# One core: ScalarE's and TensorE's orders rewritten around the carries of a spiking scan, one chunk kept dense, mask loads moved

## The chip, the cores and the metric

The kernel runs on one core of one Trainium2 chip. The metric is the device time of one execution in microseconds (us). All arithmetic is fp32, apart from masks and step marks.

## What is computed

The reference, cut to what matters. `x` is (2, 2048, 512): two batches of 2048 rows. First each element of a row integrates its rate in steps of time (axis 1), four substeps a step, and a spike is added to `x`; then a linear-time form of attention is added: the query of a head is one vector per batch, so that every row gets the same attention output.

```python
# layer 0: rates = relu(x) * 0.001, over the sequence
for _ in range(4):
    voltage = voltage + rate_t
    spikes = floor(voltage)
    voltage = voltage - spikes
x = x + all_spikes / 0.001
# layer 1: 16 heads of 32
a = einsum('bhe,bhse->bhs', tp, q)        # tp = cond @ Wt.T
qmod = einsum('bhs,bhse->bhe', a, q)      # one query per head
scores = qmod . k / sqrt(32); mask; softmax over s; o = scores . v
x = x + o @ Wo.T                          # the same row for each t
```

## The kernel before, in words

**Tiling.** A batch is 4 chunks of 512 rows; k = 0 to 7 numbers the chunks of both batches. A chunk has 4 groups of 128 channels. A unit u is one group of one chunk, channels on the partitions and time along the free axis; there are 32 units, and a pair (`PAIR`) is two of them. VectorE goes through 16 halves h = 0 to 15, one pair each; half h works on chunk h // 2.

**A half on VectorE** (`half`). Two scans (L829, 128x1024: each row's rate twice, 512 rows) give the voltage path without a reset. Counting the steps at or above 1 (L835) gives the place of the spike (L867). GpSimd gathers the `x` of that place from DRAM by an indirect DMA (`fetch`, L577). In the half after it, VectorE turns that into a rate (L873, after the gather has landed), goes through four substeps on 128x2 tiles (L894 to L910), and sets the start of what is left of the chunk (L935, L943). The rates before the spike were zeroed by L860.

**Carry.** ScalarE sums these late rates (`carry`, L647, two activations over 128x2056) into `vend`, the voltage with which the same group's next chunk starts. So the first scan of half h+2 waits for the first activation of carry(h), and carry(h) waits for L943 in half h+1. The last chunk of a batch (k = 3 and 7) has no carry. Each engine runs its instructions in the order in which they are written; there is no scheduler.

**Spiked x.** The spike is put into the copy of `x` in the output tensor in DRAM: SP writes the loaded chunk out (`keep_x`), GpSimd writes two spiked values (`put`, L588), and SP loads the chunk back (`load_x1`). TensorE turns it by transposes (`turn_x1`), and ScalarE evicts these into `xT` (`turn_evict`, L617). Only the last chunk of all (k = 7) is kept "dense": VectorE marks the step in a row of 0 and 1 (`mark_step`, L844), and adds mark times spike to `xT` (`add_spikes`, L953); ScalarE has copied `xT` from the same PSUM tile as the rates (L638), and TensorE turns the result back into `xn` (`last_back`).

**Loads and rates.** TensorE transposes the loaded `x` into `pin` (`pair_in`), and ScalarE makes the rates of a unit out of it (`pair_evict`, L632) into a ring of 8. Four weights come through the staging slot and are transposed through `pbk` (`weight`, `weight_evict`).

**Attention.** Per chunk: `back_A` (L250), `A_evict` (L666, L670), with a transpose by TensorE between them (`turn_A`), `back_Y` (L257). After the fourth chunk of a batch: `mid_y`, `mid_w` (which ends in the scores, L285), `mid_exp`, `mid_sum` (L293, the weighted sum), `mid_tot`, `mid_z`, then the output row (`pe_row_parts` L1296, `row_sum` L1304). VectorE's parts of it for batch 0 stand between the halves (`early`, `between`). The masks (4 loads of 1 MB, `load_mask`) take the place of the rate ring, and VectorE casts them (`convert_masks`, L1030) for a check that all rows of the mask are alike. Last, GpSimd adds the output row to batch 0 (L549), VectorE and GpSimd to batch 1 (L1135), and SP writes out.

**What sets the order.** Four lists written out by hand: SP's transfers, each behind `gathered(h)` (the rate of half h has been read, L873); ScalarE's list from L735 on; TensorE's from L1310 on; VectorE's halves.

## Time and profile before

| | us |
|---|---|
| median of 3 runs (lowest, highest) | 273.18 (271.26, 275.99) |
| the profiled execution | 274.58 |
| its span, first to last instruction | 272.9 |
| busy: VectorE, TensorE, GpSimd, ScalarE | 191.9, 153.7, 138.0, 123.8 |
| mean granted TensorE clock, share of full speed | 0.724 |

1.68 us of the profiled execution lie around its span. No engine is busy throughout: VectorE, the busiest, 70% of the span. In the 40 slices of the page TensorE's clock goes between 0.5 and full speed, and is at full speed from about 216 to 256 us.

### The profile page before, as it was taken

Reading aid. Unit: us, or ns where it says so; the run is one execution under the profiler, and the core shown is the slowest. Engines: PE = TensorE matmul, PEld = TensorE weight load, DVE = VectorE, ACT = ScalarE, POOL = GpSimd, SP = SyncE. Lnnn points to the kernel's source line nnn. Section 1 sums busy time; section 2 is a strip of 40 time slices with the busy share of each in tenths; the row PEclk is TensorE's granted clock in tenths of the full one; section 3 lists DMA queues with packets and bytes.
Section 4 is the critical chain, followed back from the end, with each engine's and each line's share of the span. In section 5 each row is a group of like instructions: output and inputs, shape, how many; then the busy total and the mean of one; then the engine's idle time right before and its main releaser. Section 6 shows DMA issues by size and latency. Waiting matters only on the chain.

```text
span 272.9 us, 3535 instructions
## 1 busy us (share of the span) xinstructions
PE 153.7 (56%) x1128; PEld 99.3 (36%) x1128; DVE 191.9 (70%) x474; ACT 123.8 (45%) x181; POOL 138.0 (51%) x147
## 2 busy tenths in 40 slices
PE   3389429507364751760867497306943876989500
PEld 2279429505243331440635125202323634335200
DVE  1969393699997696999859791899429477842630
ACT  3431937345894580485354905982171334122100
POOL 6071406037779576586672854057601319960330
PEclk9999955557975555795555559755795799999955
DMA  5809063085464844714544081210006932652194
GB/s 151 311 0 299 11 185 126 10 298 146 171 183 153 275 154 154 245 65 165 140 171 154 0 257 52 95 64 0 0 2 229 418 135 77 232 217 93 75 377 170
DMA packets 22967, 41.34 MB, mean 152 GB/s; under 512 B 2776, under 2 KB 5024, under 8 KB 22432
## 3 DMA queue, kind: packets, MB, share of 16 engines
q1 hardware_dynamic: 21024, 41.03, 43.6%
q0 software_dynamic: 1920, 0.03, 0.5%
q8 instruction: 10, 0.16, 0.3%
q14 instruction: 13, 0.11, 0.1%
HBM read 25.32 MB, written 15.74 MB: 150 GB/s over the span
## 4 chain that ended last, share of the span: by engine, by line
PE 24%; issue 20%; DMA 15%; DVE 15%; POOL 11%; ACT 10%; SPq 1%; POOLq 1%; DVEq 0%; ACTq 0%
POOL xn L549 9%; DVE arena L829 7%; PE pbk L239 5%; DMA xn<-out_dram 4%; ACT arena L647 4%; DMA xT<-in_L_cond_Wt_dram 4%; DMA out_dram<-xstar,place 3%; PE pM L1322 3%; PE pM L1333 2%; PE pAP L250 2%; DMA xn<-in_x_dram 2%; DVE arena L835 2%; PE pS L285 2%; PE pin L239 2%; ACT arena L632 2%
## 5 line engine op out<-in xcount | busy, mean ns | idle before, releaser
L577 POOL DMA_INDIRECT xstar<-in_x_dram,place x32 | 40.8, 1276 | 69.9 <-DVE place L867 65.0
L829 DVE TENSOR_TENSOR_SCAN arena<-arena,vend 128x1024 f32<-128x1024 f32 x24 | 56.4, 2351 | 26.6 <-issue 26.2
L647 ACT ACTIVATE arena<-arena 128x2056 uint8<-128x2056 f32 x24 | 46.0, 1917 | 12.3 <-DVE arena L943 11.2
L588 POOL DMA_INDIRECT out_dram<-xstar,place x28 | 47.2, 1685 | 8.5 <-issue 8.5
L632 ACT ACTIVATE arena<-pin 128x1024 f32<-128x1024 f32 x32 | 31.4, 1024 | 21.0 <-PE pin L239 20.9
L239 PE MATMUL pbk<-ident,xn 128*128 128x128 f32 x112 | 21.9, 364 | 33.3 <-DMA xn<-out_dram 32.5
L239 PE MATMUL pin<-ident,xn 128*128 128x128 f32 x128 | 28.3, 387 | 18.9 <-ACT arena L632 7.3
L549 POOL TENSOR_TENSOR xn<-xn,arena 128x512 f32<-128x512 f32 x21 | 24.9, 1221 | 22.5 <-ACT arena L726 22.5
L617 ACT COPY xT<-pbk 128x512 f32<-128x512 f32 x32 | 18.1, 586 | 36.4 <-PE pbk L239 36.3
L239 PEld LDWEIGHTS pbk<-ident,xn 128*128 128x128 f32 x112 | 17.5, 188 | 38.6 <-DMA xn<-out_dram 33.7
L239 PEld LDWEIGHTS pin<-ident,xn 128*128 128x128 f32 x128 | 21.8, 201 | 25.9 <-issue 15.1
L853 DVE SCALAR_TENSOR_TENSOR arena<-arena,cnt 128x513 f32<-128x513 f16 x32 | 24.0, 752 | 0.0
L563 POOL COPY arena<-vend 128x1 f32<-128x1 f32 x24 | 13.6, 589 | 18.7 <-ACT arena L647 18.7
L829 DVE TENSOR_TENSOR_SCAN arena<-arena,vinit 128x1024 f32<-128x1024 f32 x8 | 18.7, 2346 | 4.2 <-ACT arena L632 4.2
L835 DVE TENSOR_SCALAR_CACHE_REDUCE arena<-arena 128x512 f32<-128x512 f32 x32 | 21.7, 679 | 0.0
L239 PE MATMUL pbk<-ident,xT 128*128 128x128 f32 x80 | 14.9, 346 | 10.2 <-DMA xT<-in_L_cond_Wt_dram 5.0
L860 DVE SCALAR_TENSOR_TENSOR arena<-arena,cnt 128x512 f32<-128x512 f16 x24 | 16.9, 748 | 0.0
L239 PEld LDWEIGHTS pbk<-ident,xT 128*128 128x128 f32 x80 | 12.0, 179 | 13.3 <-issue 6.4
L257 PE MATMUL pY<-xn,A_sb 128*32 128x512 f32 x64 | 11.1, 774 | 3.6 <-ACT A_sb L670 2.1
L250 PE MATMUL pAP<-xT,U 128*32 128x128 f32 x256 | 10.3, 311 | 4.7 <-ACT xT L617 4.7
L873 DVE TENSOR_SCALAR rstar<-xstar 128x2 f32<-128x2 f32 x16 | 2.5, 156 | 12.1 <-DMA xstar<-in_x_dram,place 12.1
L904 DVE SCALAR_TENSOR_TENSOR nvlt<-vpre 128x2 f32<-128x2 f32 x64 | 9.8, 153 | 1.0 <-DVE vpre L894 0.3
(144 smaller groups left out, 232.0 us busy)
## 6 DMA issues: line engine op xcount, KB each, us to landing
out_dram<-xn SPq DMA_DIRECT2D x11, 1024.0 KB, 5.3
xn<-in_x_dram SPq DMA_DIRECT2D x7, 1024.0 KB, 6.2
xn<-out_dram SPq DMA_DIRECT2D x7, 1024.0 KB, 5.3
arena<-in_mask_SxS_bk_dram SPq DMA_DIRECT2D x4, 1024.0 KB, 10.4
out_dram<-xn SPq DMA_DIRECT2D x7, 512.0 KB, 4.9
xn<-in_x_dram SPq DMA_DIRECT2D x4, 256.0 KB, 3.8
xT<-in_L_cond_Wt_dram SPq DMA_DIRECT2D x1, 1024.0 KB, 10.0
xT<-in_L_cond_Wq_dram SPq DMA_DIRECT2D x1, 1024.0 KB, 7.4
```

The costliest lines, as they stand in the source:

```text
L239: last = nc.tensor.transpose(dst[:, i * P:(i + 1) * P], s, ident[:, :])
L250: last = nc.tensor.matmul(pAP[slab(t), 0:P], U[:, g, b, :], xT[:, slot, g, t * P:(t + 1) * P], start=(g == 0), stop=(g == G - 1))
L549: nc.gpsimd.tensor_tensor(xn[:, b * NT + t, :], xn[:, b * NT + t, :], orow, ALU.add).then_inc(s_add, 1)
L577: nc.gpsimd.indirect_dma_start(xstar[:, u:u + 1], None, x_flat, bass.IndirectOffsetOnAxis(ap=place[:, u:u + 1], axis=0), element_offset=ch ...
L588: nc.gpsimd.indirect_dma_start(out_flat, bass.IndirectOffsetOnAxis(ap=place[:, u:u + 1], axis=0), xstar[:, u:u + 1], None, element_offset= ...
L617: nc.scalar.copy(dst, pbk[use % 2][:, :]).then_inc(s_bkout, 1)
L632: nc.scalar.activation(rate_of(u).rearrange("p (n two) -> p n two", two=2), pin[u % 2][:, :].unsqueeze(2).to_broadcast([P, CHUNK, 2]), ACT ...
L647: nc.scalar.activation(spilt, rest_of(u).unsqueeze(2).to_broadcast([P, CHUNK + 2, SUB]), ACT.Copy, accum_out=vend[:, u // G, u % G:u % G + ...
L829: nc.vector.tensor_tensor_scan(path[:, u % 2, 2:PATH], rate_of(u), rate_of(u), begin, ALU.add, ALU.add).then_inc(s_path, 1)
L835: nc.vector.tensor_scalar(path[:, u % 2, 2:PATH:2], path[:, u % 2, 3:PATH:2], 1.0, None, ALU.is_ge, ALU.add, accum_out=steps_of(u)).then_i ...
L853: nc.vector.scalar_tensor_tensor(path[:, u % 2, 0:PATH:2], left[:, 0:CHUNK + 1], steps_of(u), path[:, u % 2, 1:PATH:2], ALU.is_equal, ALU. ...
L860: nc.vector.scalar_tensor_tensor(rate_of(u)[:, 1::2], left[:, 0:CHUNK], steps_of(u), rate_of(u)[:, 0::2], ALU.is_lt, ALU.mult).then_inc(s_ ...
```

## The change

- ScalarE's list: pairs 2 and 3 are evicted ahead of the first weight; `A_evict` is taken out of `turn_evict` and stands behind the next carry; for batch 1 the carries 11 to 13 stand ahead of `turn_evict(4)`, `turn_evict(5)` and more; `mid_w` is cut in two.
- TensorE's list follows: pairs 2 and 3 ahead of the first weight; `turned_products` is written out; the last transposed weight goes ahead of chunk 2; `mid_w` and `mid_exp` are cut in two, with `pair_in(14)`, `pair_in(15)` and `turn_x1(4)` put ahead of parts of them.
- Chunk 3 is kept dense as chunk 7 is: `scattered(k)` gives way to `carried(k)`. So SP writes and loads it no more, GpSimd makes 4 writes fewer, VectorE has 4 marks and 4 additions more, ScalarE 4 copies more. `last_back` becomes `dense_products(k)`.
- SP: `load_mask(1)` to `(3)` wait for the gather of the last half; `load_mask(0)` goes ahead of the last `load_x1`.
- VectorE: `mid_q`, `mid_scores` and `mid_share` of batch 0 one half earlier; `time_products` one later; `mid_o(0)` behind the last spikes and the first two casts.
- GpSimd: `fill(1)` at h = 15. `ps_mcol` moves from `pAP` to `pM`.

```diff
-        def scattered(k):
-
-            return k < B * NC - 1
+        def dense(u):
+
+            k = u // G
+            assert not carried(k)
+            return k // NC * G + u % G + 1
...
                 load_x(1, 0)
-                keep_x(0, 3)
-                gathered(6)
                 sp.wait_ge(s_bk, USE_WV + G)
                 sp.dma_start(wstage, w_rows(wo)).then_inc(s_wo, 16)
+                gathered(6)
                 load_x1(0, 2)
+                load_x(1, 1)
                 gathered(7)
-                load_x(1, 1)
                 keep_x(1, 0)
-                gathered(8)
-                load_x1(0, 3)
...
                 load_mask(0)
+                load_x1(1, 2)
+                gathered(15)
+                sp.wait_ge(s_path, UNITS)
                 load_mask(1)
-                sp.wait_ge(s_path, UNITS - 2)
                 load_mask(2)
-                sp.wait_ge(s_path, UNITS)
                 load_mask(3)
...
-                        if not scattered(k):
+                        if not carried(k):
                             if g == 0:
-                                act.wait_ge(s_sp, 1)
+                                if k == SLOTS - 3:
+                                    act.wait_ge(s_tp, 1)
+                                else:
+                                    act.wait_ge(s_sp, 1)
                             nc.scalar.copy(xT[:, k % SLOTS, g, :], pin[u % 2][:, :]).then_inc(s_xT, 1)
...
                 turn_evict(0)
                 carry(3)
+                A_evict(0, 0)
...
                 carry(8)
-                turn_evict(3)
                 mid_y_rows(0)
-                carry(9)
                 mid_y_cols(0)
                 mid_y_heads(0)
+                carry(9)
                 pair_evict(12)
                 pair_evict(13)
+                mid_w(0)
+                mid_w_cols(0)
                 carry(10)
-                mid_w(0)
+                pair_evict(14)
+                carry(11)
                 turn_evict(4)
-                carry(11)
-                pair_evict(14)
+                mid_exp(0)
+                A_evict(1, 0)
+                mid_part(0)
+                carry(12)
                 pair_evict(15)
-                carry(12)
-                mid_exp(0)
-                mid_part(0)
-                turn_evict(5)
                 carry(13)
                 mid_z_rows(0)
+                turn_evict(5)
+                A_evict(1, 1)
...
-                    if not scattered(h // HALVES):
+                    if not carried(h // HALVES):
                         mark_step(u)
                         mark_step(u + 1)
-                        if not scattered((h - 1) // HALVES):
-                            add_spikes(u - 2)
-                            add_spikes(u - 1)
+                    if h and not carried((h - 1) // HALVES):
+                        add_spikes(u - 2)
+                        add_spikes(u - 1)
...
                 convert_masks(0)
+                mid_o(0)
                 convert_masks(1)
...
                 mid_w(0)
-                turned_products(4)
                 pair_in(14)
+                mid_scores(0)
                 pair_in(15)
+                turn_x1(4)
+                mid_top(0)
+                back_A(4)
                 mid_exp(0)
+                turn_A(4)
                 back_Y(4)
                 mid_sum(0)
-                turned_products(5)
+                mid_tot(0)
+                turn_x1(5)
+                back_A(5)
+                turn_A(5)
```

ScalarE around carry(3) and carry(4). Before: carry(2), four evictions of the turned chunk 0, its `A`, carry(3), the rates of pairs 6 and 7, the third weight, carry(4).

```order
L647 ACTIVATE arena,vend<-arena 128x2056 x2
L617 COPY xT<-pbk 128x512 x4
L666 COPY A_rows<-pAP 128x128
L670 COPY A_sb<-pAP 128x128
L647 ACTIVATE arena,vend<-arena 128x2056 x2
L632 ACTIVATE arena<-pin 128x1024 x4
L617 COPY wvT<-pbk 128x512 x4
L647 ACTIVATE arena,vend<-arena 128x2056 x2
```

After, from behind carry(3) on to carry(4):

```order
L665 COPY A_rows<-pAP 128x128
L669 COPY A_sb<-pAP 128x128
L631 ACTIVATE arena<-pin 128x1024
L640 COPY xT<-pin 128x512
L631 ACTIVATE arena<-pin 128x1024
L640 COPY xT<-pin 128x512
L631 ACTIVATE arena<-pin 128x1024
L640 COPY xT<-pin 128x512
L631 ACTIVATE arena<-pin 128x1024
L640 COPY xT<-pin 128x512
L616 COPY wvT<-pbk 128x512 x4
L649 ACTIVATE arena,vend<-arena 128x2056 x2
```

The two rows of `A` stand behind carry(3) instead of ahead of it, and each rate has a copy into `xT` behind it; all of it stands ahead of carry(4).

ScalarE from carry(10) to carry(11), before (L690 and L692 are `mid_w`):

```order
L647 ACTIVATE arena,vend<-arena 128x2056 x2
L690 ACTIVATE rows<-pY 128x512
L692 COPY w_sb<-pS 128x4x16
L617 COPY xT<-pbk 128x512 x4
L666 COPY A_rows<-pAP 128x128
L670 COPY A_sb<-pAP 128x128
L647 ACTIVATE arena,vend<-arena 128x2056 x2
```

After, from the parts of `mid_w` (L689, L693) on:

```order
L689 ACTIVATE rows<-pY 128x512
L693 COPY w_sb<-pS 128x4x16
L649 ACTIVATE arena,vend<-arena 128x2056 x2
L631 ACTIVATE arena<-pin 128x1024
L640 COPY xT<-pin 128x512
L631 ACTIVATE arena<-pin 128x1024
L640 COPY xT<-pin 128x512
L649 ACTIVATE arena,vend<-arena 128x2056 x2
```

`mid_w` has moved ahead of carry(10). Between carry(10) and carry(11) stand two rates with their copies instead of `mid_w`, four evictions and `A`.

VectorE at its end, before: second path value and marks of half 15, additions of the pair before, `mid_o(0)` (L1069, L1070), then the rate of the last gather.

```order
L853 SCALAR_TENSOR_TENSOR arena,vprev<-arena,cnt 128x513
L844 TENSOR_SCALAR arena<-arena,cnt 128x514 x2
L953 SCALAR_TENSOR_TENSOR xT<-arena,spk,xT 128x512 x2
L1069 TENSOR_TENSOR qsel<-pM,headmask 128x128
L1070 TENSOR_REDUCE ocol<-qsel 128x4
L873 TENSOR_SCALAR rstar<-xstar 128x2
L894 TENSOR_TENSOR vpre<-vprev,rstar 128x2
```

After, from the spike of the last half on:

```order
L932 TENSOR_SCALAR spk<-vpre 128x2
L968 SCALAR_TENSOR_TENSOR xT<-arena,spk,xT 128x512 x2
L1045 CAST arena<-arena 128x2048 x2
L1084 TENSOR_TENSOR qsel<-pM,headmask 128x128
L1085 TENSOR_REDUCE ocol<-qsel 128x4
L1045 CAST arena<-arena 128x2048 x4
```

`mid_o(0)` (L1084, L1085) stands behind the last gather, the last additions and two casts of masks.

## Rows read from the trace of the kernel before

**Rows 1.** Waits (engine, line, releaser: us in total, times, longest).

```profile
DVE arena L829 <- issue: 26.2, 6, 8.8
...
DVE rstar L873 <- DMA xstar<-in_x_dram,place: 12.1, 6, 4.7
```

**Rows 2.** Timeline of VectorE, from half 4 to half 5 (start, duration, engine, line, operation).

```profile
60.66 2.35 DVE L829 TENSOR_TENSOR_SCAN arena<-arena,vend 128x1024 f32<-128x1024 f32 x1
...
68.95 0.17 DVE L943 SCALAR_TENSOR_TENSOR arena<-nvlt,arena 128x2 f32<-128x2 f32 x1
...
71.25 2.35 DVE L829 TENSOR_TENSOR_SCAN arena<-arena,vend 128x1024 f32<-128x1024 f32 x1
```

**Rows 3.** Timeline of VectorE: halves 2 and 15 start, and what half 2 ends with.

```profile
32.60 2.35 DVE L829 TENSOR_TENSOR_SCAN arena<-arena,vend 128x1024 f32<-128x1024 f32 x1 [4.24 <-issue]
...
49.87 0.29 DVE L1022 COPY U<-pM 128x128 f32<-128x128 f32 x1 [6.47 <-PE pM L1333]
...
202.80 2.35 DVE L829 TENSOR_TENSOR_SCAN arena<-arena,vend 128x1024 f32<-128x1024 f32 x1 [8.78 <-issue]
```

**Rows 4.** Timeline of ScalarE: rates, carries, the exponential and its share.

```profile
42.39 1.94 ACT L632 ACTIVATE arena<-pin 128x1024 f32<-128x1024 f32 x2 [4.66 <-PE pin L239]
...
75.29 2.02 ACT L632 ACTIVATE arena<-pin 128x1024 f32<-128x1024 f32 x2 [0.21 <-PE pin L239]
...
79.81 1.92 ACT L647 ACTIVATE arena<-arena 128x2056 uint8<-128x2056 f32 x1
...
92.11 0.27 ACT L666 COPY A_rows<-pAP 128x128 f32<-128x128 f32 x1 [2.05 <-PE pAP L250]
...
174.33 0.58 ACT L638 COPY xT<-pin 128x512 f32<-128x512 f32 x1
...
184.02 0.71 ACT L697 ACTIVATE arena<-arena,nmx 128x512 f32<-128x512 f32 x1
...
190.20 0.26 ACT L704 ACTIVATE part<-pAP,mx 128x1 f32<-128x1 f32 x1 [3.60 <-PE pAP L1268]
196.25 1.07 ACT L617 COPY xT<-pbk 128x512 f32<-128x512 f32 x2 [5.78 <-PE pbk L239]
...
200.70 1.92 ACT L647 ACTIVATE arena<-arena 128x2056 uint8<-128x2056 f32 x1
```

**Rows 5.** DMA issues, part 6 of the page (KB each, us to landing).

```profile
xn<-in_x_dram SPq DMA_DIRECT2D x7, 1024.0 KB, 6.2
```

**Rows 6.** Timeline of TensorE: products at either clock, and the last starts.

```profile
95.12 1.97 PE L239 MATMUL pin<-ident,xn 128*128 128x128 f32 x8
...
158.23 6.10 PE L285 MATMUL pS<-xT,w_sb 128*32 128x512 f32 x32 [0.30 <-ACT w_sb L692]
...
208.91 1.92 PE L264 MATMUL pM<-comb,rows 128*128 128x32 f32 x8 [6.68 <-DVE comb L1064]
...
220.26 1.04 PE L1296 MATMUL pS<-woT,ocol 128*32 128x512 f32 x8
...
223.06 1.08 PE L250 MATMUL pAP<-xT,U 128*32 128x128 f32 x32
...
235.59 3.64 PE L285 MATMUL pS<-xT,w_sb 128*32 128x512 f32 x32
```

**Rows 7.** Timeline of VectorE: marks, additions, last gather and casts.

```profile
211.93 0.89 DVE L844 TENSOR_SCALAR arena<-arena,cnt 128x514 uint8<-128x514 f16 x2
212.72 1.41 DVE L953 SCALAR_TENSOR_TENSOR xT<-arena,spk,xT 128x512 f32<-128x512 uint8 x2
...
219.37 0.17 DVE L873 TENSOR_SCALAR rstar<-xstar 128x2 f32<-128x2 f32 x1 [4.71 <-DMA xstar<-in_x_dram,place]
...
222.85 7.29 DVE L1030 CAST arena<-arena 128x2048 f16<-128x2048 uint16 x6
```

**Rows 8.** Stretches: us; busy us of PE, PEld, DVE, ACT, POOL; clock, DMA share, GB/s.

```profile
208.00:214.00 6.00, 4.40 (x43) 3.70 (x44) 5.86 (x22) 0.48 (x2) 2.57 (x3) 0.50 1.02 395
...
222.00:256.00 34.00, 30.41 (x297) 15.51 (x297) 19.61 (x32) 9.04 (x23) 19.67 (x16) 1.00 0.34 125
```

117 lines of the change are left out of this document (63 added, 54 removed).

## The prediction

> **Method.** A starting time s(h) of a half is that of its first scan. I follow s(h) from half 2 to half 15 through the changed orders, then the way from half 15 to the last dense chunk, then the tail. Times are on the scale of the profiled span, 272.9 us. About 2% is what a measurement of this kernel can tell from no change.
>
> **What bounds the kernel now.** First the shares of the page, then the waits, then VectorE's timeline, then what ScalarE did ahead of each late start. VectorE is the busiest engine and still idles 30%. Its largest wait stands ahead of the scans, 26.2 us in six places, and the releaser is only "issue"; the second is for the gather, 12.1 us in six places [rows 1]. An undisturbed half takes 71.25 - 60.66 = 10.6 us, and the carry fits into it exactly: its start value is ready at 68.95 + 0.17, that is +8.5, and one activation takes 202.80 - 200.70 = 2.1 [rows 2 to 4]. So s(h+1) is never under s(h) + 10.6 inside a batch, and each us that ScalarE comes late to a carry is one us of the kernel. From half 2 to 15 the trace has 202.80 - 32.60 = 170.2 us, 13 x 10.6 would be 137.8: 32 us are waits [rows 2, 3]. Behind 223.06, when TensorE starts the last dense chunk, come 272.9 - 223.06 = 49.8 us of one chain at full clock [rows 6, 8].
>
> **Start.** Before, carry(0) stood behind the rates of pair 2, which waited for the first weight. Its start value is as early as ever, 26.2 (half 1 itself is not touched). It now can start there: one activation to 28.3, VectorE free at about 28.5. s(2) = 28.5 instead of 32.60 [rows 3].
>
> **Half 3.** The next x is asked for 2.4 us into half 2 and takes 6.2 [rows 5]: before 41.2, now 37.1. The two rates behind it ended at 42.39 + 1.94 = 44.3, 3.1 behind the landing [rows 4]; now 40.2. carry(1) behind them: 42.3 = s(3). The products for U ended at 49.87, 8.7 behind the landing [rows 3], now 45.8, and are read only at the end of half 3: that wait of 6.5 goes, the one for x stays (3.2 us above 10.6). s(4) = 53.1 with the copy of U, s(5) = 63.7.
>
> **Half 6, where some of it is given back.** carry(3) starts at 63.7 - 10.6 + 8.5 = 61.6 and takes 4.2, to 65.8. Only then comes A of chunk 0; from such an A to the end of the next first transposes it was (95.12 + 1.0) - 92.11 = 4.0 [rows 4, 6]. Four rates at 0.9, each with its copy at 0.58 less overlap, are 1.4 a unit, 5.6 in all; before, the same stretch was without copies. Then the third weight: from the last rate to carry(4) it was 79.81 - 77.31 = 2.5 with its transposes ahead, here 3.2, since TensorE fills only behind the last unit [rows 4]. 65.8 + 4.0 + 5.6 + 3.2 = 78.6, one activation, and s(6) = 80.9 against the 74.3 of the undisturbed period. Of the gain 1.0 is left here (before, s(6) was 10.7 behind 71.25).
>
> **Halves 7 to 10.** Dense chunk 3 costs VectorE four marks (0.89 for two) and four additions (1.41 for two) [rows 7]: 4.6 us in all. The two marks in half 6 lie under the carry; half 7 has no late rates to zero, so it is 9.2 + 0.9 + 1.4 = 11.5; half 8 is 10.6 + 1.4 = 12.0. s(7) = 91.5, s(8) = 103.0, s(9) = 115.0. carry(8) may start at 123.5. ScalarE has by then the turned chunk 2, four rates and the four evictions of dense chunk 3 behind it; I take it to fit at full clock (free at 121 to 122) and to be 3 to 4 us late at half clock. s(10) = 125.6, s(11) = 136.5 with `mid_q`. What the dense chunk removes (a write, four scattered values and a load of 1 MB) waited for nothing that VectorE needs; its worth is that Y, and so the scores, come earlier.
>
> **Halves 12 to 15.** Ahead of carry(10) now stand four rates (4.2), `mid_w`'s product and its transposes behind two fills: carry(9) ends at 138.3, the rates at 142.5, the product takes about 2 at half clock, and its eviction, the transposes and theirs 2.6 (estimates from the 1.0 of four transposes at that clock, [rows 6]). ScalarE is free at about 147.1 against 145.0: s(12) = 149.2. The scores (6.10 at half clock [rows 6]) end at 153, under the rates of pair 14, so carry(11) is in time: s(13) = 149.2 + 10.6 + 1.6 (`mid_scores`) = 161.4. From the end of carry(11), 161.9, ScalarE has four evictions and A (200.70 - 196.25 = 4.4), and exponential to share (190.20 + 0.26 - 184.02 = 6.4) [rows 4], 0.5 more at half clock: carry(12) starts at 173.2, 2.7 late. s(14) = 175.3. Pair 15 (2.8) fits ahead of carry(13): s(15) = 185.9. Of the waits for gathers, the packed halves now meet those that late carries hid. Before, they were 12.1 us in six places, the first in half 1; a part of it lies under the waits that stay. Bounds 0 and 8; I take 2.1, near the 1 to 1.6 that one such wait costs: s(15) = 188.0, 14.8 earlier.
>
> **From half 15 to the last dense chunk.** Two ways, and the later one counts. ScalarE and TensorE: carry(13) ends 2.0 behind s(15); then `mid_z_rows` 0.6, four evictions, A, its transpose and Y of chunk 5, which stood ahead of carry(13) before (at full clock 4.4 for evictions and A [rows 4], 1.8 for Y and hand-overs, 6.2; at half clock 8.6, with A, Y and transposes about 0.9, 0.9 and 0.6 longer), and the stretch from `mid_z` to the last dense chunk, 223.06 - 208.91 = 14.15 [rows 6]. Together 25.3 (22.9 at full clock). VectorE: the last gather is read 219.37 - 202.80 = 16.6 behind s(15) [rows 3, 7], additions end and casts begin 3.5 later, two casts 2.4, `mid_o(0)` 0.6, then from row parts to the dense chunk 223.06 - 220.26 = 2.8 [rows 6, 7], 26.0 with 0.1 for the semaphore. With three masks behind the gather it may come up to 1.9 earlier, so 24.1 to 26.0. I take 25.3. Before it was 223.06 - 202.80 = 20.3: 5.0 are given back, and `mid_o(0)` behind the casts is what keeps VectorE's way from being shorter.
>
> For the masks the row is this: in the 6 us around the last gather's issue the DMA engines were busy throughout at 395 GB/s [rows 8], and the gather kept VectorE waiting 4.71 us, its longest [rows 7]. The Trainium skill ("Trainium Kernel Development and Optimization", Key Constraints) says that transfers issued by SyncE and GpSimd run on the same 16 DMA engines and interleave; by that rule the gather wins all it can, VectorE's way is the 24.1, and the other way decides, which leaves the sum as it is.
>
> **Tail.** 49.8 as before, if the clock is up. Masks 1 to 3 have over 9 us until the first sums of them. Dense chunk at 188.0 + 25.3 = 213.3; span 213.3 + 49.8 = 263.1; 1.7 around it: 264.8. The profiled execution before was 274.58 and the median 273.18, 0.5% less, so on the scale of the median 263.4 us, 3.6% faster.
>
> **Rivals.** (a) *The gather takes the carry's place.* Six or seven halves run at 10.6 to 12 us, where the gather is ready no earlier than it is read. For: 12.1 us of such waits stand in a trace that has few packed halves [rows 1]. Against: halves 4 and 5 ran undisturbed [rows 2]. Price 8 instead of 2.1: 269.3 us. (b) *Better than the sum.* TensorE at full clock where I have taken half (3 us in halves 12 to 14, 2.4 in the last way): 258 us. For: new work is put ahead of its waits. Against: full clock in halves 8 to 14 of before is seldom. (c) *Slower: the clock in the tail.* `row parts` of batch 0 now wait for the last gather and two casts. If TensorE idles there, and stays at half clock for the tail, the scores alone cost 6.10 - 3.64 = 2.5 more [rows 6]. At the same ratio, 1.68, its 30.4 busy us of the tail would be 20.7 more; those of the mask check and fillers are off the chain, and evictions hide some: I take 13 us, between 2.5 and 20.7. For: after 6.7 us of idling ahead of 208.91 the clock was 0.50 until 214 [rows 6, 8]. Against: from 222 to 256 TensorE is busy 30.4 of 34 us and stays at 1.00 [rows 8], and short products of the mask check are written into its gaps. It ends above before as soon as more than three quarters of the tail run at half clock: 276.4 us. The Trainium skill ("TensorE: Matmul & The Clock Gate", HAM oscillation) says that a wait of TensorE in mid-kernel throws the clock back and the next burst starts slow; by that rule the first products of the tail pay, not all. (d) *It doesn't do what it says*: A and weights still stand ahead of carries (half 6), and the dense chunk's evictions delay carry(8) at half clock: 4 us less gain, 267.4; this is inside the main case's spread.
>
> **Chances.** The sum with (d) as its edge 0.55, its own range 259 to 268; (a) 0.20, which falls within 2%; (b) 0.15; (c) 0.07; a rest of 0.03. The main case falls within 2% of before (above 267.7) in a small part, none slower. Faster by over 2%: 0.72; within 2%: 0.21; slower: 0.07. The range goes from halfway into (b) to just beyond (a), 257 to 271.
>
> **What would show it.** Right: s(2) near 28.5, s(3) near 42, no wait of VectorE for U; a wait of some 6 us ahead of half 6; s(15) between 184 and 192; ScalarE going from carry(13) straight to four evictions; the last dense chunk about 25 us behind s(15), about 50 ahead of the end. Wrong: VectorE's wait for gathers above 15 us in total (a); a mean clock in the last 50 us well under 1.00 (c); a late carry(8) (d); TensorE waiting for `mid_o(0)` over 3 us (my two ways wrongly weighed).

## The result: 5.0% faster, and the profile after

The changed kernel takes 258.56 us (median of 4 runs, 257.35 to 260.26), the kernel before 272.89 on the same chip (median of 4): ratio 0.9498 [0.9413, 0.9584], 14.3 us less. The profiled execution took 259.26 us with a span of 257.5. I had said 263.4 us, with a range of 257 to 271. Executions over 1.5% above the fastest of the same kernel are slow ones: the ratios leave them out, and where one of a run's four is such, the time given for that run below is the median of the other three.

The page after: busy time and instructions of each engine, the granted clock in 40 slices, and the issues of the masks.

```profile
PE 142.7 (55%) x1128; PEld 94.7 (37%) x1128; DVE 191.0 (74%) x480; ACT 125.1 (49%) x185; POOL 133.3 (52%) x143
...
PEclk9997555557577759799657798696577799999955
...
arena<-in_mask_SxS_bk_dram SPq DMA_DIRECT2D x4, 1024.0 KB, 6.0
```

VectorE does as much as before (191.0 us against 191.9) in 15.4 us less span. TensorE's clock goes up and down as before until it stays at full speed from slice 33 to 38, about 206 to 245 us. A mask now lands in 6.0 us instead of 10.4. The waits after (columns as in [rows 1]):

```profile
DVE arena L839 <- issue: 11.2, 5, 6.4
...
DVE rstar L885 <- DMA xstar<-in_x_dram,place: 9.5, 4, 3.8
```

The wait ahead of the scans fell from 26.2 us to 11.2, the one for gathers from 12.1 to 9.5 [rows 1]. VectorE's timeline after (start, duration, engine, line, operation, idle time before it and who ended it): the scans that start halves 2, 3, 4, 6, 8, 14 and 15, and between them the copy of U and the gathers of halves 7 and 15.

```profile
27.97 2.35 DVE L839 TENSOR_TENSOR_SCAN arena<-arena,vend 128x1024 f32<-128x1024 f32 x1
...
42.75 2.35 DVE L839 TENSOR_TENSOR_SCAN arena<-arena,vend 128x1024 f32<-128x1024 f32 x1 [2.89 <-issue]
...
53.16 0.29 DVE L1037 COPY U<-pM 128x128 f32<-128x128 f32 x1
53.36 2.35 DVE L839 TENSOR_TENSOR_SCAN arena<-arena,vend 128x1024 f32<-128x1024 f32 x1
...
80.86 2.35 DVE L839 TENSOR_TENSOR_SCAN arena<-arena,vend 128x1024 f32<-128x1024 f32 x1 [6.39 <-issue]
...
102.27 2.35 DVE L839 TENSOR_TENSOR_SCAN arena<-arena,vinit 128x1024 f32<-128x1024 f32 x1
107.14 0.17 DVE L885 TENSOR_SCALAR rstar<-xstar 128x2 f32<-128x2 f32 x1 [2.53 <-DMA xstar<-in_x_dram,place]
...
171.91 2.35 DVE L839 TENSOR_TENSOR_SCAN arena<-arena,vend 128x1024 f32<-128x1024 f32 x1
...
182.48 2.35 DVE L839 TENSOR_TENSOR_SCAN arena<-arena,vend 128x1024 f32<-128x1024 f32 x1 [0.62 <-issue]
...
197.60 0.17 DVE L885 TENSOR_SCALAR rstar<-xstar 128x2 f32<-128x2 f32 x1 [3.82 <-DMA xstar<-in_x_dram,place]
```

Half 2 starts 4.6 us earlier than in [rows 3], the copy of U has no wait (it had 6.47), and half 15 starts at 182.48 instead of 202.80. But the longest wait left, 6.39, stands ahead of half 6. Read this way, the first scans of the halves and the last dense chunk give the account of the change (us):

| start of | half 2 | 5 | 6 | 10 | 12 | 13 | 14 | 15 | dense chunk | end |
|---|---|---|---|---|---|---|---|---|---|---|
| before | 32.6 | 71.2 | 81.9 | 127.7 | 154.3 | 171.5 | 183.5 | 202.8 | 223.1 | 272.9 |
| forecast | 28.5 | 63.7 | 80.9 | 125.6 | 149.2 | 161.4 | 175.3 | 188.0 | 213.3 | 263.1 |
| after | 28.0 | 63.9 | 80.9 | 126.7 | 148.5 | 160.9 | 171.9 | 182.5 | 208.5 | 257.5 |
| after is earlier by | 4.6 | 7.3 | 1.0 | 1.0 | 5.8 | 10.6 | 11.6 | 20.3 | 14.6 | 15.4 |

The 7.3 us that the first halves gain are down to 1.0 at half 6. Nearly all that is left at the end comes between halves 10 and 15; 5.7 of it are given back ahead of the last dense chunk. ScalarE's timeline around carries 4, 10 and 12 tells why (L649 is the carry; the first rows are `A` of chunk 0, the first rate and the third weight):

```profile
65.87 0.25 ACT L665 COPY A_rows<-pAP 128x128 f32<-128x128 f32 x1
...
70.01 1.02 ACT L631 ACTIVATE arena<-pin 128x1024 f32<-128x1024 f32 x1 [3.07 <-PE pin L241]
...
75.54 1.17 ACT L616 COPY wvT<-pbk 128x512 f32<-128x512 f32 x2
...
78.76 1.92 ACT L649 ACTIVATE arena<-arena 128x2056 uint8<-128x2056 f32 x1
...
146.25 0.21 ACT L693 COPY w_sb<-pS 128x64 f32<-128x64 f32 x1 [1.40 <-PE pS L241]
146.36 1.92 ACT L649 ACTIVATE arena<-arena 128x2056 uint8<-128x2056 f32 x1
...
161.04 1.06 ACT L616 COPY xT<-pbk 128x512 f32<-128x512 f32 x2
...
169.62 0.26 ACT L705 ACTIVATE part<-pM,mx 128x1 f32<-128x1 f32 x1 [1.46 <-PE pM L1278]
169.81 1.92 ACT L649 ACTIVATE arena<-arena 128x2056 uint8<-128x2056 f32 x1
```

carry(4) starts at 78.76 directly behind the weight. VectorE had made its start value at 72.4, 8.5 into half 5 (63.95) as in [rows 2]: 6.4 us late, VectorE's 6.39. carry(12) starts 0.2 behind the part of `mid_part(0)` at 169.62, and VectorE has hardly a gap ahead of half 14. TensorE's timeline over the same stretch and up to the tail:

```profile
168.21 1.07 PE L259 MATMUL pY<-xn,A_sb 128*32 128x512 f32 x8 [0.36 <-ACT A_sb L669]
...
169.51 3.64 PE L295 MATMUL pS<-xn,pT 128*32 128x512 f32 x32
...
185.51 1.97 PE L241 MATMUL pbk<-ident,xn 128*128 128x128 f32 x8 [11.11 <-ACT xT L616]
...
197.45 3.82 PE L241 MATMUL pbk<-ident,xn 128*128 128x128 f32 x16 [2.24 <-DMA xn<-out_dram]
...
204.77 1.07 PE L259 MATMUL pY<-xn,A_sb 128*32 128x512 f32 x8 [0.35 <-ACT A_sb L669]
205.65 1.04 PE L1306 MATMUL pS<-woT,ocol 128*32 128x512 f32 x8
207.40 1.12 PE L1314 MATMUL pS<-pT,same 128*128 128x512 f32 x2 [0.70 <-ACT pT L721]
208.45 1.08 PE L252 MATMUL pAP<-xT,U 128*32 128x128 f32 x32
...
220.98 3.64 PE L287 MATMUL pS<-xT,w_sb 128*32 128x512 f32 x32
```

The products of 168.21 (Y of chunk 4) and 169.51 (the weighted sum) run at full clock, 1.07 and 3.64 us; at half clock eight products of Y take 1.93 (run 9 below), and 32 as in the weighted sum 6.10 [rows 6]. After 11.11 us of idling the eight transposes at 185.51 take 1.97, at half clock, and the sixteen at 197.45 take 3.82. In the tail the scores are at 3.64 again. The chain that ended last, where it passes into that stretch (start, duration, what held it):

```profile
182.71 2.96 POOL out_dram L587
...
185.97 5.97 DMA out_dram<-xstar,place
191.95 5.46 DMA xn<-out_dram
```

From 182.71 to 201.3 it is, in this execution, not VectorE: the last spiked values are written (issued at 185.97, landed 5.97 later), the chunk is loaded (5.46), and TensorE turns it in the 3.82 us shown above. `A`, Y (204.77), row parts (205.65) and `row_sum` (207.40) follow close on each other, then the dense chunk. (Behind `row_sum` the recorded chain goes on with GpSimd's additions and a gap of 14.91 us; that the dense chunk follows `row_sum` is read from TensorE's timeline.)

### The profile page after: what moved, and what is told of

Read it like the earlier page. It is cut to its first block, busy times and chain, and to the rows that moved or that the text cites. A ratio compares the mean times of both kernels' runs of the same rounds, so it can differ in the third digit from the quotient of the medians.

```text
span 257.5 us, 3542 instructions
## 1 busy us (share of the span) xinstructions
PE 142.7 (55%) x1128; PEld 94.7 (37%) x1128; DVE 191.0 (74%) x480; ACT 125.1 (49%) x185; POOL 133.3 (52%) x143
## 4 chain that ended last, share of the span: by engine, by line
DVE 32%; issue 23%; DMA 14%; POOL 10%; ACT 8%; PE 8%; POOLq 1%; DVEq 0%; SPq 0%; ACTq 0%
DVE arena L839 15%; POOL xn L548 8%; DVE arena L845 6%; DMA xstar<-in_x_dram,place 6%; ACT arena L649 4%; DMA xn<-in_x_dram 4%; PE pin L241 3%; ACT arena L631 3%; DVE arena L872 3%; DMA out_dram<-xstar,place 2%; DMA xn<-out_dram 2%; DVE nvlt L916 2%; DVE vpre L922 2%; PE pbk L241 1%; PE pY L259 1%
## 5 line engine op out<-in xcount | busy, mean ns | idle before, releaser
L839 DVE TENSOR_TENSOR_SCAN arena<-arena,vend 128x1024 f32<-128x1024 f32 x24 | 56.4, 2350 | 11.4 <-issue 11.2
L649 ACT ACTIVATE arena<-arena 128x2056 uint8<-128x2056 f32 x24 | 46.0, 1917 | 30.4 <-DVE arena L958 29.3
L587 POOL DMA_INDIRECT out_dram<-xstar,place x24 | 50.9, 2123 | 7.3 <-issue 7.3
L548 POOL TENSOR_TENSOR xn<-xn,arena 128x512 f32<-128x512 f32 x21 | 23.0, 1132 | 29.6 <-ACT arena L727 29.6
L241 PE MATMUL pin<-ident,xn 128*128 128x128 f32 x128 | 26.5, 369 | 20.5 <-DMA xn<-in_x_dram 9.3
L241 PE MATMUL pbk<-ident,xT 128*128 128x128 f32 x96 | 17.1, 332 | 9.4 <-DMA xT<-in_L_cond_Wq_dram 5.5
L616 ACT COPY xT<-pbk 128x512 f32<-128x512 f32 x28 | 15.9, 586 | 11.1 <-PE pbk L241 11.1
L241 PEld LDWEIGHTS pbk<-ident,xT 128*128 128x128 f32 x96 | 13.5, 170 | 11.9 <-DMA xT<-in_L_cond_Wq_dram 5.6
L872 DVE SCALAR_TENSOR_TENSOR arena<-arena,cnt 128x512 f32<-128x512 f16 x24 | 16.9, 747 | 0.0
L252 PE MATMUL pAP<-xT,U 128*32 128x128 f32 x256 | 12.2, 354 | 5.0 <-ACT xT L616 3.8
L562 POOL COPY arena<-vend 128x1 f32<-128x1 f32 x24 | 9.6, 429 | 7.4 <-ACT arena L649 7.4
L252 PEld LDWEIGHTS pAP<-xT,U 128*32 128x32 f32 x256 | 9.4, 146 | 8.9 <-ACT xT L616 6.2
L1223 PE MATMUL pAP<-ident,A_rows 128*128 128x128 f32 x8 | 2.8, 356 | 14.0 <-ACT A_rows L665 14.0
```

What stands on the lines that cost most here:

```text
L241: last = nc.tensor.transpose(dst[:, i * P:(i + 1) * P], s, ident[:, :])
L252: last = nc.tensor.matmul(pAP[slab(t), 0:P], U[:, g, b, :], xT[:, slot, g, t * P:(t + 1) * P], start=(g == 0), stop=(g == G - 1))
L548: nc.gpsimd.tensor_tensor(xn[:, b * NT + t, :], xn[:, b * NT + t, :], orow, ALU.add).then_inc(s_add, 1)
L587: nc.gpsimd.indirect_dma_start(out_flat, bass.IndirectOffsetOnAxis(ap=place[:, u:u + 1], axis=0), xstar[:, u:u + 1], None, element_offset= ...
L616: nc.scalar.copy(dst, pbk[use % 2][:, :]).then_inc(s_bkout, 1)
L649: nc.scalar.activation(spilt, rest_of(u).unsqueeze(2).to_broadcast([P, CHUNK + 2, SUB]), ACT.Copy, accum_out=vend[:, u // G, u % G:u % G + ...
```

## The experiments

Three theories stand in the expectations. O (order): each us by which ScalarE is late for a carry is a us of the kernel, if no later wait swallows it; so the gain is made of parts that can be undone one by one. L: the way from half 15 to the dense chunk is set by the last write, load and turned chunk, not by `mid_o(0)` behind the casts, as I had written. N: what goes earlier there only changes places, as the work has to be done in any case. Every kernel is the changed one with one edit. All were timed in 3 rounds beside the kernel before on the same chip. The kernel before took 269.56 us on the chip of the first four, 272.73 on that of the next four, 270.8 on that of the last four (medians of all seven executions), and the changed kernel itself has ratio 0.9498 on one chip and 0.9617 [0.9543, 0.9691] on another; the two intervals overlap. So I compare within a chip where I can, and take nothing under 1 point for shown. Of these three chips only that of the last four ran the changed kernel itself. On the other two its place is taken by run 1 and by runs 6 and 7, and that their edits change nothing rests on ratios from different chips and on their traces.

**1. Masks as before** (and the last `load_x1` ahead of them).

```diff
                 gathered(14)
+                load_x1(1, 2)
...
                 load_mask(0)
-                load_x1(1, 2)
-                gathered(15)
-                sp.wait_ge(s_path, UNITS)
                 load_mask(1)
+                sp.wait_ge(s_path, UNITS - 2)
                 load_mask(2)
+                sp.wait_ge(s_path, UNITS)
                 load_mask(3)
```

> The changed kernel (258.6 us) with only the mask loads put back: two masks are asked for as soon as the last carry is done, the third two units before the end, all behind the last load of spiked x. Theory G (the last gather and VectorE's way set the last dense chunk): masks of 3 to 4 MB slow the last gather by 1 to 2 us, so about 260 us. Rival L (the last load of spiked x sets it, VectorE's way has 2 to 3 us to spare): the write ahead of that load lands sooner, since no mask is in front of it, and the time is 257 to 258.5 us.

257.81 us, ratio 0.9573 [0.9493, 0.9653]. The last gather is read 198.50 - 182.02 = 16.5 us behind half 15, with the masks moved it is 15.1; the dense chunk starts 25.5 behind it, with them moved 26.0. The gather wins its 1.4 us, and the end doesn't move: another chain decides. The move of the masks is worth nothing that I can measure. This kernel is the control of the next three.

**2. Pairs 2 and 3 behind the first weight again**, TensorE's list to match.

```diff
                 pair_evict(1)
+                weight_evict(wtT, USE_WT)
                 pair_evict(2)
                 pair_evict(3)
-                weight_evict(wtT, USE_WT)
```

> The changed kernel with only pairs 2 and 3 put back behind the first weight, on ScalarE and TensorE. Theory O (each us that a carry comes late is a us of the kernel): half 2 starts at 32.6 instead of 28.0, all later halves by 4.6 us later, 263.2 us. Rival S (the wait of 6.4 us ahead of half 6 absorbs it, since a weight's DMA or other transfers set it): no more than 1 us, 259.6 us at most.

260.31 us, ratio 0.9689 [0.961, 0.9768]: 2.5 us above the control. The intervals of the two ratios overlap, but the shortest execution here, 259.57 us, is longer than the control's longest, 258.70. The trace is of the longest of the four, 265.29. Half 2 starts at 31.70, and everything up to half 10 comes 3.7 to 3.9 us later than in run 1 (half 5 67.6 against 63.9, half 6 83.7 against 80.0, half 10 129.6 against 125.8); at half 15 it is 3.0. The long wait ahead of half 6 hides none of it, as what makes that wait (`A`, rates, weight) starts behind carry(3) itself and moves along.

**3. U read one half earlier, as before.**

```diff
-                    elif h == 3:
+                    elif h == 2:
                         time_products()
```

> The changed kernel with only VectorE's copy of U put back to the end of half 2. Theory O: the products of U end at 46.2, VectorE waits for them and starts half 3 there instead of at 42.8; 3.7 us later, 262.3 us. Rival S (later waits absorb it): within 1 us, 259.6 us at most.

261.33 us, ratio 0.9691 [0.9606, 0.9777]: 3.5 above the control. VectorE's timeline of this kernel, the copy of U and the first scan of half 3:

```profile
46.04 0.29 DVE L1037 COPY U<-pM 128x128 f32<-128x128 f32 x1 [7.30 <-PE pM L1343]
46.24 2.34 DVE L839 TENSOR_TENSOR_SCAN arena<-arena,vend 128x1024 f32<-128x1024 f32 x1
```

VectorE stands 7.30 us for the products, and half 3 starts at 46.24 instead of 42.75. The carry was ready; the copy ahead of the scan was in its way. Half 10 comes at 129.4, 3.6 later than in run 1. Runs 2 and 3 bring back a wait each, in different engines, at much the same price.

The same trace holds something that nobody put in, the start of half 14:

```profile
175.75 2.35 DVE L839 TENSOR_TENSOR_SCAN arena<-arena,vend 128x1024 f32<-128x1024 f32 x1 [1.79 <-ACT arena L649]
```

With the same lists as the changed kernel, TensorE's granted clock was 0.50 from 163 to 174 here, where the changed kernel had 0.55 from 164 to 166 and 1.00 from 166 to 170. The part of `mid_part(0)` came 10.4 us behind the end of carry(11) instead of 8.6, and carry(12) made VectorE wait 1.79 us. So the step from half 13 to 14 took 12.8 us instead of 11.0.

**4. Batch 1's order as before**: carries 11 to 13 behind turned chunks, `mid_w` behind carry(10), carry(9) ahead of two parts of `mid_y`, VectorE's parts one half later, TensorE to match. The diff shows ScalarE's list.

```diff
                 pair_evict(13)
+                carry(10)
                 mid_w(0)
                 mid_w_cols(0)
-                carry(10)
-                pair_evict(14)
-                carry(11)
                 turn_evict(4)
-                mid_exp(0)
                 A_evict(1, 0)
-                mid_part(0)
-                carry(12)
+                carry(11)
+                pair_evict(14)
                 pair_evict(15)
-                carry(13)
-                mid_z_rows(0)
+                carry(12)
+                mid_exp(0)
+                mid_part(0)
                 turn_evict(5)
                 A_evict(1, 1)
+                carry(13)
+                mid_z_rows(0)
```

> The changed kernel with the orders of ScalarE, TensorE and VectorE's parts of the attention put back from carry 9 on to the last turned chunk; chunk 3 stays dense and the early part stays as changed. Theory O: from half 10 to half 15 the kernel before took 75.1 us and the changed one 55.7; with the scores' products earlier by the dense chunk, 12 to 17 us of this come back, less up to 5 of the last stretch, which gets shorter again: 266 to 272 us. Rival D (most of the gain is the dense chunk's, which brings Y and the scores forward): under 263 us.

272.28 us, ratio 1.0106 [1.0017, 1.0194]: 14.5 above the control, as slow as the kernel before. ScalarE's timeline of this kernel, the evictions of the turned chunk 5 and carry(13) behind them:

```profile
190.76 1.07 ACT L616 COPY xT<-pbk 128x512 f32<-128x512 f32 x2 [6.62 <-PE pbk L241]
...
194.36 0.27 ACT L665 COPY A_rows<-pAP 128x128 f32<-128x128 f32 x1 [1.20 <-PE pAP L252]
...
195.21 1.92 ACT L649 ACTIVATE arena<-arena 128x2056 uint8<-128x2056 f32 x1
```

ScalarE waits 6.62 us for TensorE to turn chunk 5, evicts it, and only then comes to carry(13), at 195.21 instead of 180.39. VectorE's wait ahead of the scans is back at 25.9 us, of which 9.63 stand ahead of half 15 and 4.73 ahead of half 13. Up to half 11 the starts are those of the changed kernel (137.3 in both); half 15 comes at 197.3, 15.3 us behind run 1's. So the order from carry(9) to carry(13) is worth about as much as the whole change; the price came out slightly above the 266 to 272 expected. The lists of three engines went back together, so how much each is worth alone is not shown; what stands ahead of carry(13) is in ScalarE's.

**5. Chunk 3 written, loaded and turned again** (the diff is long; its core):

```diff
+                keep_x(0, 3)
...
+                load_x1(0, 3)
...
-                A_evict(0, 3)
-                back_evict(0, 3)
                 carry(8)
+                turn_evict(3)
+                A_evict(0, 3)
...
-                dense_products(3)
+                turn_x1(3)
+                back_A(3)
+                turn_A(3)
+                back_Y(3)
```

> The changed kernel with only chunk 3 put back: written out, four spiked values scattered, loaded back, turned and evicted behind carry 8; VectorE loses 4 marks and 4 additions, ScalarE 4 copies. Theory O: half 6 starts 2.3 us earlier and halves 7 and 8 are 3.7 shorter, but the turned chunk and Y come at about 135 instead of 122, so carry 9 waits behind them and the scores come later: 261 to 266 us. Rival C (the 4.6 us of VectorE count one for one, and nothing waits for Y): 252 to 255 us.

261.17 us, ratio 0.9573 [0.9519, 0.9627]; on this chip runs 6 and 7, which changed nothing that I can measure, took 257.90 and 257.81, so some 3 us. Half 6 starts 1.7 to 2.1 us ahead of those two (77.67 against 79.77 and 79.33), as no copies stand ahead of carry(4). Halves 7 to 9 win nothing more, though VectorE has no marks and additions to make: what that saves it spends in waits for gathers, 1.88 us in half 7 and 3.62 in half 8, where runs 6 and 7 have one wait of 2.55 and 2.49. Half 10 comes at 123.7, 1.4 to 1.9 us ahead. There it waits for the next gather:

```profile
129.58 0.17 DVE L882 TENSOR_SCALAR rstar<-xstar 128x2 f32<-128x2 f32 x1 [3.50 <-DMA xstar<-in_x_dram,place]
```

SP had issued two loads of 1 MB at 120.48 and 120.91, just ahead of that gather's 121.20 and 122.56, and the first of the two is the load of chunk 3 that the dense chunk does away with; the same gather costs runs 6 and 7 no wait. VectorE makes the start value of carry(9) at 135.8; carry(9), which stands behind turned chunk 3 and `mid_y`, starts at 136.65, only 0.9 later; half 11 starts at 138.8 against 136.3 and 135.8. Half 15 and the last dense chunk are 1.5 to 2.6 later. So most of what the dense chunk buys between the halves is that its transfers no longer meet gathers (15.0 us of waits for them in this trace, 9.5 in the changed kernel's), and only the smaller part is ScalarE's order; I had expected the turned chunk to be what makes carry(9) late. The rest of the price is the tail: in this execution it took 51.2 us, and TensorE's timeline there has a product at half clock that takes 1.07 otherwise:

```profile
219.03 2.21 PE L278 MATMUL pY<-wk_sb,qsel 128*32 128x512 f32 x8
```

**6. `mid_o(0)` ahead of the last gather again.**

```diff
+                    elif h == 15:
+                        mid_o(0)
...
                 convert_masks(0)
-                mid_o(0)
```

> The changed kernel with only batch 0's output heads (the two small operations behind the first casts) put back between the halves. Theory G (my prediction: their place behind the last gather sets when the last dense chunk starts): 2 to 3 us faster, 256 us. Rival L (the turned last-but-one chunk sets it, whose load of spiked x comes late): no change, 258 to 259.5 us.

257.90 us, ratio 0.9472 [0.9403, 0.954]; the dense chunk starts 25.2 behind half 15. No gain, as theory L says; but any chain that leaves `mid_o(0)` out would say the same. What I had named as the thing that keeps this stretch long keeps nothing.

**7. Mask 0 behind the last `load_x1`.**

```diff
-                load_mask(0)
                 load_x1(1, 2)
+                load_mask(0)
```

> The changed kernel with only the first mask load moved behind the last load of spiked x, so that 1 MB less stands in front of the scattered values for which that load waits. Theory L: the scattered value landed 6.0 us behind its issue and takes 4.5, all behind it is 1.5 us earlier, 257 us. Rival G: no change, since the last gather sets the end, or 1 us slower, since it then meets this mask.

257.81 us, ratio 0.9457 [0.9402, 0.9512]. From the issue of the last write to that of the load it is 190.67 - 185.22 = 5.45 us instead of 191.95 - 185.97 = 5.98, and the dense chunk starts 25.3 behind half 15 instead of 26.0 (but 25.2 in run 6 and 25.0 in run 12, with the mask ahead). The 1.5 us expected aren't there; 0.5 to 0.7 in the trace is too little for the times. Inconclusive, and the trace of run 12 (below) shows why an earlier load need not help.

**8. carry(4) between pairs 6 and 7.** If O holds, the 6.4 us ahead of half 6 are to be had as well.

```diff
                 pair_evict(6)
+                carry(4)
                 pair_evict(7)
                 weight_evict(wvT, USE_WV)
-                carry(4)
```

> The changed kernel with carry 4 moved on ScalarE from behind pair 7 and the third weight to between pairs 6 and 7. Theory O: half 6 starts at 74.9 instead of 80.9; the turned chunk 1 then stands late ahead of carry 5 (free at about 86.4 against a start value at 83.4), so half 7 is only 3 us earlier, 255.6 us. Rival S (transfers of batch 1's first chunk, whose issue hangs on earlier gathers, or gathers themselves take over): under 1 us, 257.6 us or more.

252.41 us, ratio 0.9274 [0.9206, 0.9342]: about 5 us under runs 6 and 7 on this chip, where 3 had been expected. VectorE's timeline of this kernel, the starts of halves 6 and 7, and the gather read in half 8:

```profile
74.89 2.39 DVE L839 TENSOR_TENSOR_SCAN arena<-arena,vend 128x1024 f32<-128x1024 f32 x1 [0.45 <-issue]
...
88.16 2.35 DVE L839 TENSOR_TENSOR_SCAN arena<-arena,vend 128x1024 f32<-128x1024 f32 x1 [3.09 <-issue]
...
101.26 0.14 DVE L885 TENSOR_SCALAR rstar<-xstar 128x2 f32<-128x2 f32 x1
```

Half 6 starts 4.4 to 4.9 us ahead of runs 6 and 7 (79.8, 79.3). At half 7 only some 2 of that are left, since carry(5) is now the late one, behind the turned chunk 1. At half 9 it is 4.4 to 4.9 again: the gather read in half 8, which cost 2.53 us of waiting in the changed kernel, is there in time. The stretches in which it is under way, of the changed kernel (columns as in [rows 8]):

```profile
96.00:100.00 4.00, 3.14 (x21) 2.35 (x18) 3.90 (x15) 2.50 (x3) 2.70 (x6) 0.81 0.02 5
100.00:104.00 4.00, 2.17 (x18) 1.62 (x16) 4.00 (x7) 3.32 (x6) 3.69 (x3) 1.00 0.87 301
```

and of this one:

```profile
96.00:100.00 4.00, 2.73 (x22) 2.19 (x22) 4.00 (x10) 3.74 (x7) 3.39 (x3) 1.00 0.50 194
100.00:104.00 4.00, 3.08 (x48) 2.43 (x48) 3.90 (x6) 2.46 (x5) 1.44 (x2) 1.00 0.42 155
```

In the changed kernel SP issues 2 MB of loads at 98.86 and 99.27, and GpSimd the gather at 99.58 and 101.54: the DMA engines are busy 0.87 of the time, and the value is read at 107.14, 5.6 behind the second issue. Here the 2 MB are issued at 90.60 and 91.01, the gather at 96.30 and 98.26, the share is 0.50 and 0.42, and it is ready within 3.0.

**9. The end reordered**: `turn_evict(5)` ahead of carry(13), `mid_o`, row parts and `row_sum` of batch 0 ahead of turned chunk 6, mask 0 behind the last `load_x1`.

```diff
+                turn_evict(5)
                 carry(13)
                 mid_z_rows(0)
-                turn_evict(5)
...
-                turn_evict(6)
-                A_evict(1, 2)
                 mid_row_parts(0)
                 mid_row(0)
+                turn_evict(6)
+                A_evict(1, 2)
...
                 mid_z(0)
+                pe_row_parts(0)
+                row_sum(0)
                 turn_x1(6)
```

> The changed kernel with its last stretch reordered: the turned chunk 5 evicted ahead of carry 13, in ScalarE's idle time there; output heads, row parts and row sum of batch 0 ahead of the turned chunk 6; the first mask behind the last load of spiked x. Theory L (from half 15 on, the load of spiked x, the turned chunk 6, A, Y, and then row parts and row sum are the chain): row parts and row sum (2.8 us) leave the chain, 255.7 us, and the last dense chunk starts 22 to 23 us behind half 15 instead of 26. Rival G (VectorE's last gather and additions set it, 19.5 us behind half 15 at the least): 252 us. Rival N (TensorE's own work has to be done anyway): no change.

255.25 us, ratio 0.9453 [0.9371, 0.9536], 4.7 us under the changed kernel on this chip (run 12). TensorE's timeline of this kernel, row parts, `row_sum`, the turned chunk 6 and the dense chunk:

```profile
193.26 1.94 PE L1307 MATMUL pS<-woT,ocol 128*32 128x512 f32 x8 [0.70 <-DVE ocol L1085]
195.90 2.08 PE L1315 MATMUL pS<-pT,same 128*128 128x512 f32 x2 [0.70 <-ACT pT L721]
197.77 3.76 PE L241 MATMUL pbk<-ident,xn 128*128 128x128 f32 x16
...
205.25 1.06 PE L252 MATMUL pAP<-xT,U 128*32 128x128 f32 x32
```

The two now fill TensorE's idle time, but at half clock they take 1.94 and 2.08 us instead of 1.04 and 1.12, and the last of them ends at 197.98, about where the chunk's transposes begin (197.77). The load of the chunk was issued at 188.68 and took 5.4 us, so it had been there since 194.1: here TensorE's own list is the late one. The dense chunk comes 23.9 behind half 15, against 25.0 in run 12: 1 us gained in this stretch, for which N has the reason, and not the 3 that the waits there amount to. The intervals of the two ratios don't overlap, so there is a gain; but the profiled execution was the longest of the four, 258.88 us against 254.90 to 257.69, and its span is 0.6 us longer than that of run 12. So of the gain in the times only 1 us is shown where it should arise.

**10. Runs 8 and 9 together.** The diff is that of both.

> The end order of the run before it and carry 4 between pairs 6 and 7. Theory O: the two gains are in different stretches and add, 6 us and 3 us: about 249.7 us. Rival: the last stretch is then short of transfers and half of it is lost, 252 us.

250.14 us, ratio 0.9239 [0.9178, 0.930], 9.8 us under run 12: the fastest kernel here, 7.6% faster than before. Half 15 starts at 176.4, 4.4 ahead of run 12, and the dense chunk 23.1 behind it, 1.9 less; another 1.9 is the tail, 48.9 us against 50.8. What is left of the wait ahead of the scans in this kernel, 7.5 us after 26.2 before:

```profile
DVE arena L839 <- issue: 7.5, 5, 3.6
```

**11. carry(5) ahead of turned chunk 1 too**, on top of run 10 and with TensorE's list to match, to take the wait that run 8 had left ahead of half 7.

```diff
-                turn_evict(1)
                 carry(5)
-                A_evict(0, 1)
                 pair_evict(8)
                 pair_evict(9)
+                turn_evict(1)
+                A_evict(0, 1)
```

> As the run before it, and carry 5 with pairs 8 and 9 ahead of the turned chunk 1 as well. Theory O: half 7 starts at 85.5 instead of 88.2, but half 8 only 1 to 2 us earlier, since the load of batch 1's first chunk is as late as before: 1 to 2 us less than that run, 248 us. Rival: A and Y of chunk 1 move back, turned chunk 2 is late, and carry 8 with it: 1 to 3 us more.

250.96 us, ratio 0.9257 [0.9168, 0.9347]: no gain, against my expectation. Half 8 starts 1.5 us earlier than in run 10 (97.2), half 9 1.2 later (111.2). VectorE's timeline of this kernel and the stretch:

```profile
102.15 0.17 DVE L885 TENSOR_SCALAR rstar<-xstar 128x2 f32<-128x2 f32 x1 [2.62 <-DMA xstar<-in_x_dram,place]
```

```profile
96.00:100.00 4.00, 3.02 (x29) 1.57 (x21) 3.54 (x3) 1.60 (x4) 3.33 (x4) 1.00 0.98 369
```

The rates of pairs 8 and 9 stand ahead of the turned chunk now, SP issues its 2 MB at 93.79, just ahead of the gather's 94.50 and 96.46, and the wait of 2.6 us is back in the same place.

**12. The changed kernel again**, as control of runs 9 to 11. No edit.

> The changed kernel itself, on the chip of the three runs before, so that they are compared on one chip. 258.6 us within 1.5 us; its ratio to the kernel before 0.94 to 0.96, s of half 15 at 182 to 183.

259.95 us, ratio 0.9617 [0.9543, 0.9691]. TensorE's timeline of this execution, the end of `mid_z(0)` and the first transposes of chunk 6:

```profile
195.97 0.47 PE L1299 MATMUL pM<-ident,rows 128*128 128x128 f32 x1 [0.39 <-ACT rows L717]
196.23 1.64 PE L241 MATMUL pbk<-ident,xn 128*128 128x128 f32 x8
```

TensorE comes to the chunk straight from its own list, without a wait for the load, which was issued at 190.38 and took 5.1. In the result's trace it had waited 2.24 us. The granted clock makes the difference: it was 1.00 from 190 to 196 there and 0.50 here, where the products of `mid_z(0)` ahead of it take 1.93 us instead of 1.08. Runs 1, 3, 6 and 7 show no wait for that load either; runs 2, 5 and 8 do (2.07, 1.88 and 1.66). So theory L holds only for the executions in which TensorE is at full clock there; in the others TensorE's own list is as late as the load or later.

## Why the prediction was right, and where it was not

**The mechanism held.** A us by which ScalarE is late for a carry is, to most of its size, a us of the kernel: runs 2 and 4 bring such waits back and cost 2.5 us (for 3.9 at half 2, 3.0 of them left at half 15) and 14.5. Run 3 brings back a wait of VectorE for TensorE's product and costs 3.5. With chunk 3 (3) the parts come to some 24 us, above the gain of 14.3. The difference is in good part what the change spends in other places: `A` and four copies moved to where they make carry(4) late (6.4, of which run 8 gets 5 back), and 5.7 us ahead of the last dense chunk.

**Halves 2 to 13.** The start times came within 0.6 us up to half 7, and within 1.3 up to half 13. The wait ahead of half 6 (said: 78.6 for carry(4), measured 78.76) is the rates with copies and the weight. Half 9 was 1.2 late for the gather of half 7, which met 2 MB of loads; half 10 too, and by half 12 that was made up, since the list of ScalarE, free at 146.36, was 0.7 better than my 147.1.

**The step that failed: carry(12).** I let it start at 173.2, 2.7 us late, with 11.3 us from the end of carry(11) to the share, at half clock. It was 169.81 - 161.04 = 8.8, on time. The eight transposes at 161.66 were still at half clock, but from 166 on TensorE ran at full clock. Forecast for half 13 to 14: 13.9 us; measured 11.0. That is 2.9 of the 5.6 us by which my span was too long. Run 3 has the same lists with the clock at 0.50 up to 174: there it takes 10.4 us to the share, carry(12) is 1.8 late, and half 13 to 14 takes 12.8. So the clock that I had assumed is most of the step's error (1.8 of 2.9), and the form of the step was sound. Another 2.1 was the allowance for gathers that packed halves would meet: one did (2.53 us in half 8), and halves 10 to 12 paid it back. The rest is 0.5 up to half 13, and 0.1 behind half 15, where by luck 0.7 more on the way to the dense chunk stand against a tail of 49.05 instead of 49.8. This is the place of my rival (b), 258 us, to which I gave 0.15; the time landed there, and on its mechanism in halves 13 and 14. Its other half, full clock in the last way, did not come (1.97 and 3.82 us for transposes).

**What the dense chunk is worth** I had wrong. I had said that the write, the scattered values and the load of 1 MB which it removes "waited for nothing that VectorE needs". Run 5 puts them back, and VectorE then waits 15.0 us for gathers instead of 9.5, 3.50 of them behind that very load.

**The claim on `mid_o(0)` was wrong**, though the number (25.3) came within 0.7. `mid_o(0)` ended at 202.65 + 0.29 = 202.94, TensorE came to row parts at 205.65 directly behind Y of chunk 6, and run 6 shows that moving it is worth nothing. In the profiled execution neither of my two ways was the late one, and that 25.3 came near is luck. A third, which I had not summed, was: last write 5.97, load 5.46, turned chunk 3.82 at half clock, `A` and Y 4.5, row parts and `row_sum`. Its write, load and turned chunk stand in the trace of before too; I had left them out. In run 12, the same kernel, it was my first way after all, ScalarE's and TensorE's at half clock, with 25.0 us from half 15 to the dense chunk: the two lie so close that the clock decides.

**The rivals.** (a), gathers take over: 9.5 us of waits instead of more than 15, so no; but in one place (half 8) it is real, and runs 8 and 11 turn it off and on; in run 5 such waits come to 15.0. (c), a slow tail: from 208 to 242 the clock was 1.00, so not in this execution. In a small form it came in others: run 12 had clocks of 0.85 and 0.81 from 211 to 221 and a tail of 50.8 us, run 9 had 0.72 and 0.60 from 210 to 220 and 51.9, while run 10, at 1.00 up to 234, took 48.9 and the changed kernel 49.05. Run 5 has one product at half clock in its tail. (d): half of it is true (the wait ahead of half 6), half not: carry(8) started at 124.64, when its start value was there.

The masks: I had let the gather win up to 1.9 us with the other way deciding; it won 1.4, and run 1 shows no worth in time. The Trainium skill ("Trainium Kernel Development and Optimization", Key Constraints), by which transfers issued by SyncE and GpSimd run on the same 16 DMA engines and interleave, agrees with the stretches of run 8: read 5.6 us after the second issue at a share of 0.87, at most 3.0 after it at 0.50 and 0.42.

**Open.** Why TensorE is back at full clock at 166 in the changed kernel and not in run 3, with the same lists, was not tried. The 4.7 us of run 9 in the times against 1.0 in its trace is open as well, as no trace of its shorter executions is on record; a tail with or without the stretch at a lower clock is worth 2 to 3 us, by the four tails above, and is a candidate.

## What to carry to other kernels

Where a loop-carried value passes between engines that run in order, write down for each turn when the value could be made and what stands ahead of it on the making engine, and move all that nobody needs yet behind it; here that was worth 14.5 us in batch 1 and 5 more at one carry that the change had left behind a weight. Then look at what comes next: a chain through DRAM (write, load, turn) can be the late one behind the two that you summed, and a step made earlier sends its transfers earlier, into or out of the way of a small gather (runs 5, 8 and 11). Undo the parts one at a time, since their worths overlap and don't add up to the whole.

## What the hardware showed that I had not expected

- From the issue of the last scattered write of single values to that of the load that waits for it, it was 5.98 to 6.18 us with 1 MB of mask issued 0.2 us ahead (the changed kernel, runs 6 and 12), and without the mask 5.63 and 5.45 (runs 1 and 7) but 3.88 and 3.87 in runs 9 and 10. So the mask explains some half a us; what the other 1.6 are is not shown.
- The gather is sensitive to when large loads are issued, not only to whether: 2 MB issued 0.7 us ahead of its first issue cost 2.5 us of waiting in the changed kernel, 2.6 in run 11 and 3.5 in run 5; issued 5.7 ahead in run 8 they cost nothing.
- The stretch from half 5 to half 6 took 16.9 us in the changed kernel and 16.1 in run 1, with the same list: the last two evictions of the weight waited 0.71 and 0.27 us for TensorE in the one and 0.26 in all in the other.
- The same kernel against the kernel before gave 0.9498 and 0.9617 on two chips. The intervals overlap, so this may be scatter; but 1.2 points are as much as two of the parts of this change are worth, and such a part needs its control on the same chip.
